# Payload scatters without clearings between them, and list 0 counted by two engines and ranked in three parts

## The edit

In `scatter_pool` the clearing of the idle tile and the wait for it are gone. In `sorts`, ScalarE does 25 of list 0's 49 counts and all 49 of lists 1 and 2, as sums of signs (a running total per block, from which VectorE takes differences). List 0's ranks come in three parts of 64, 144 and 624 columns. The block numbers of each list are kept in a tile of their own, and those of lists 1 and 2 are made by VectorE after the second and the third part of list 0's ranks.

```diff
@@ -35,7 +35,8 @@
 ET = 832
 AC = 16
 AR = 4
-EARLY = 208
+EARLY = (64, 208)
+SHARE = 25
 E1 = 131072
 FT = E1 // P
 AD = 64
@@ -65,7 +66,7 @@
 FIRST = 8
 FILL = 16
 PW = 4
-assert EM < ET and EL <= P and ET % AC == 0 and EARLY % AC == 0 and FT * P == E1 and NG0 % RING == 0 and NG0 % DRING == 0 and NG1 % RING == 0
+assert EM < ET and EL <= P and ET % AC == 0 and all(n % AC == 0 for n in EARLY) and FT * P == E1 and NG0 % RING == 0 and NG0 % DRING == 0 and NG1 % RING == 0
 
 
 class Chain:
@@ -151,7 +152,6 @@
         self.ones = kp("ones", [P, P])
         self.epsc = kp("epsc", [P, 1])
         self.rowid = kp("rowid", [P, 1])
-        self.idle = kp("idle", [P, P])
         self.giota = kp("giota", [P, GC])
         self.mean = kp("mean", [P, NB])
         self.rstd = kp("rstd", [P, NB])
@@ -222,7 +222,8 @@
         ctx, sb, ps, sem = self.scope()
         with ctx:
             key, oth = sb("key", [P, 3, FT], I32), sb("oth", [P, FT], I32)
-            hi, mask = sb("hi", [P, FT], BF16), sb("mask", [P, FT], BF16)
+            his, mask = sb("his", [P, 3, FT], BF16), sb("mask", [P, FT], BF16)
+            signs, edges, cum = sb("signs", [P, FT], BF16), sb("edges", [P, NB]), sb("cum", [P, 3, NB])
             posf, zero = sb("posf", [P, FT]), sb("zero", [P, FT])
             rank = ps("rank", [P, FT])
             turned = ps("turned", [1, GC * P])
@@ -243,6 +244,7 @@
                 sem(x) for x in ("s_pad", "s_sort", "s_tot", "s_pre", "s_gsum", "s_gturned", "s_zeroed", "s_lo0", "s_pos0",
                                  "s_lo", "s_var", "s_std"))
             s_key = [sem(f"s_key{n}") for n in range(3)]
+            s_hi, s_cum = sem("s_blocks"), sem("s_cum")
             ld = [sem(f"s_attr{j}") for j in range(AR)]
             done = sem.pool(AR)
             NC = ET // AC
@@ -268,8 +270,10 @@
                     pool.wait_ge(s_lo, c + 1)
                     if c == 0:
                         pool.wait_ge(s_pos0, 1)
-                    if c == EARLY // AC:
+                    if c == EARLY[0] // AC:
                         pool.wait_ge(s_pos0, 2)
+                    if c == EARLY[1] // AC:
+                        pool.wait_ge(s_pos0, 3)
                     for k in range(AC):
                         t = c * AC + k
                         pool.indirect_dma_start(
@@ -316,8 +320,24 @@
 
             @block.scalar
             def _(act):
+                def counts(n):
+
+                    cc = FT if n == 2 else ET
+                    act.wait_ge(s_hi, n + 1)
+                    before = SHARE + NB * (n - 1) if n else 0
+                    for b in range(NB if n else SHARE):
+                        if before + b:
+                            act.wait_ge(s_cum, before + b)
+                        nc.scalar.activation(signs[:, 0:cc], his[:, n, 0:cc], ACT.Sign, scale=-1.0, bias=edges[:, b:b + 1],
+                                             accum_out=cum[:, n, b:b + 1]).then_inc(s_cum, 1)
+
+                counts(0)
                 act.wait_ge(s_lo0, 1)
                 for c in range(NC):
+                    if c == EARLY[1] // AC:
+                        counts(1)
+                    if c == EARLY[1] // AC + 6:
+                        counts(2)
                     if c >= AR:
                         act.wait_ge(done[c % AR], 16 * AC * (c // AR))
                     nc.scalar.activation(rows[:, c % AR, :, ED], lo0[:, c * AC:(c + 1) * AC], ACT.Copy).then_inc(s_lo, 1)
@@ -347,9 +367,9 @@
 
                 c(v.tensor_tensor(lows[:, :], self.iota[:, :], self.rowid[:, 0:1].to_broadcast([P, P]), ALU.is_gt))
 
-                def ranks(lo, hi_, keep):
-
-                    mm, hh, rk = mask[:, lo:hi_], hi[:, lo:hi_], rank[:, lo:hi_]
+                def ranks(g, lo, hi_, keep):
+
+                    mm, hh, rk = mask[:, lo:hi_], his[:, g, lo:hi_], rank[:, lo:hi_]
                     for b in range(NB):
                         c(v.tensor_scalar(mm, hh, self.iota[:, b:b + 1], None, ALU.is_equal))
                         c(v.tensor_tensor_scan(rk, mm, none[:, lo:hi_], base[:, b:b + 1], ALU.add, ALU.add))
@@ -359,17 +379,29 @@
                             c.n = c.n + 1
                         c(v.copy_predicated(posf[:, lo:hi_], mm.bitcast(U16), rk))
 
+                c(v.tensor_scalar(edges[:, :], self.iota[:, 0:NB], 0.5, None, ALU.add))
+
+                def block_numbers(g):
+                    cc = FT if g == 2 else ET
+                    dve.wait_ge(s_key[g], 32)
+                    c(v.tensor_scalar(mi[:, 0:cc], key[:, g, 0:cc], 7, None, ALU.logical_shift_right))
+                    v.tensor_copy(his[:, g, 0:cc], mi[:, 0:cc]).then_inc(s_hi, 1)
+                    dve.wait_ge(s_hi, g + 1)
+
+                block_numbers(0)
                 for g in range(3):
                     cc, ng, ge = ET if g < 2 else FT, NGS[g], KS[g] * P
-                    kk, hh, mm, m2 = key[:, g, 0:cc], hi[:, 0:cc], mask[:, 0:cc], mi[:, 0:cc]
-                    dve.wait_ge(s_key[g], 32)
-                    c(v.tensor_scalar(m2, kk, 7, None, ALU.logical_shift_right))
-                    c(v.tensor_copy(hh, m2))
-
-                    for b in range(NB):
+                    kk, hh, mm, m2 = key[:, g, 0:cc], his[:, g, 0:cc], mask[:, 0:cc], mi[:, 0:cc]
+                    if g == 0:
+                        dve.wait_ge(s_hi, 1)
+                    signed = NB if g else SHARE
+                    for b in range(signed, NB):
                         c(v.tensor_scalar(mm, hh, self.iota[:, b:b + 1], None, ALU.is_equal, ALU.add,
                                           accum_out=tot[:, b:b + 1]))
-                    v.tensor_copy(base[:, :], tot[:, :]).then_inc(s_tot, 1)
+                    dve.wait_ge(s_cum, SHARE + NB * g)
+                    c(v.tensor_tensor(tot[:, 1:signed], cum[:, g, 1:signed], cum[:, g, 0:signed - 1], ALU.subtract))
+                    c(v.tensor_scalar(tot[:, 0:1], cum[:, g, 0:1], float(cc), None, ALU.add))
+                    v.tensor_scalar(tot[:, 0:signed], tot[:, 0:signed], 0.5, None, ALU.mult).then_inc(s_tot, 1)
                     if g == 0:
                         c(v.tensor_scalar(m2, kk, P - 1, None, ALU.bitwise_and))
                         v.tensor_copy(lo0[:, :], m2).then_inc(s_lo0, 1)
@@ -385,12 +417,14 @@
                     c(v.tensor_scalar(posf[:, 0:cc], zero[:, 0:cc], float(ng * ge + P), None, ALU.add))
 
                     if g == 0:
-                        for n, (a, z) in enumerate(((0, EARLY), (EARLY, ET))):
-                            ranks(a, z, n == 0)
+                        for n, (a, z) in enumerate(((0, EARLY[0]), EARLY, (EARLY[1], ET))):
+                            ranks(g, a, z, n < 2)
+                            if n:
+                                block_numbers(n)
                             v.tensor_scalar(pos0[:, a:z], posf[:, a:z], -1.0, None, ALU.add).then_inc(s_pos0, 1)
                             dve.wait_ge(s_pos0, n + 1)
                     else:
-                        ranks(0, cc, False)
+                        ranks(g, 0, cc, False)
                         c(v.tensor_scalar(self.pos[g][:, :], posf[:, 0:cc], -1.0, None, ALU.add))
 
                         c(v.tensor_scalar(m2, self.pos[g][:, :], P - 1, None, ALU.bitwise_and))
@@ -421,12 +455,12 @@
 
     def scatter_slots(self, sem, g, lo, hi):
 
-        return dict(g=g, lo=lo, hi=hi, done=sem.pool(2), idle=sem(f"s_idle{g}_{lo}"))
+        return dict(g=g, lo=lo, hi=hi, done=sem.pool(2))
 
     def scatter_pool(self, pool, s):
 
 
-        g, lo, hi, done, idle = s["g"], s["lo"], s["hi"], s["done"], s["idle"]
+        g, lo, hi, done = s["g"], s["lo"], s["hi"], s["done"]
         out = self.pay_sorted[g]
         last = pool.to_reg(out.shape[0] - 1)
         issued = [0, 0]
@@ -439,9 +473,6 @@
                 out=out, out_offset=bass.IndirectOffsetOnAxis(ap=self.pos[g][:, lo + n:lo + n + 1], axis=0),
                 in_=self.pay[g][:, lo + n, :], in_offset=None,
                 bounds_check=last, oob_is_err=False).then_inc(done[j], 16)
-            if n % 2:
-                pool.memset(self.idle[:, :], 0.0).then_inc(idle, 1)
-                pool.wait_ge(idle, n // 2 + 1)
         for j in range(2):
             if issued[j]:
                 pool.wait_ge(done[j], 16 * issued[j])
```

## The program it belongs to

```python
def reference(x, src, dst, edge_attr_32, ...):
    edge_index = stack([src, dst])                       # 106250 edges
    # edge features -> 64, mean over the edges of each source node (list 0: keys src)
    x = x + L0_gnn(layernorm(x), edge_index, edge_attr_32, ...)
    # 6 experts of 3 layers, the 2 best of each node
    x = x + L0_ffn(layernorm(x), ...)
    # 2 graph attention layers over the edges by dst (list 1: keys dst)
    x = x + L1_gnn(layernorm(x), ..., src, dst)
    # router = graph attention over 131072 other edges (list 2), then 4 experts
    x = x + L1_ffn(layernorm(x), ..., L1_ffn_edge_index)
    return x
```

## Where the time went without the edit

| what | before |
|---|---|
| time, median of 3 runs | 8173.12 us (8167.27 to 8198.01) |
| the profiled execution | 8179.65 us, span 8177.9 us |
| busy GpSimd (POOL) | 5852.7 us, 72% |
| busy VectorE (DVE) | 5392.1 us, 66% |
| busy TensorE (PE) | 4396.1 us, 54% |
| busy ScalarE (ACT) | 3584.6 us, 44% |
| payload scatters (L438) | 1856, 1857.5 us busy, 667.6 us idle just before them |
| attribute scatters (L275) | 832, 841.4 us busy, 389.2 us idle just before them |

### One profiled run, no edit

One profiled execution on the slowest core, in us unless ns is written; L12 is line 12 of the kernel. 1 busy time (PEld: TensorE's weight loads), 2 busy tenths in 40 slices (PEclk: granted clock), 3 DMA queues, 4 the chain that ended last, 5 costly groups with the idle time before them and its releaser, 6 DMA issues. The chain is left out here.

```text
span 8177.9 us, 116177 instructions
## 1 busy us (share of the span) xinstructions
PE 4396.1 (54%) x22490; PEld 2786.9 (34%) x22610; DVE 5392.1 (66%) x18777; ACT 3584.6 (44%) x11436; POOL 5852.7 (72%) x6709
## 2 busy tenths in 40 slices
PE   0000008915269992466666656666612677777768
PEld 0000007912135551344444434444411344444435
DVE  9999308913112221577777767777741899999987
ACT  0000003401012220277777547777721688888872
POOL 2777777777777777777777777777777777777750
PEclk9999999956589996699999979999966799999989
DMA  5111111200010000134434323444310211111113
GB/s 160 26 25 26 24 22 42 47 2 3 2 29 1 1 1 1 51 107 108 108 108 108 84 74 107 108 108 108 107 29 5 41 28 27 28 27 28 28 32 117
DMA packets 476255, 426.34 MB, mean 52 GB/s; under 512 B 269726, under 2 KB 409876, under 8 KB 475668
## 3 DMA queue, kind: packets, MB, share of 16 engines
q0 software_dynamic: 214016, 282.62, 15.0%
q1 hardware_dynamic: 224020, 120.13, 5.4%
q10 hardware_dynamic: 37632, 17.48, 0.9%
HBM read 341.50 MB, written 78.72 MB: 51 GB/s over the span
## 5 line engine op out<-in xcount | busy, mean ns | idle before, releaser
L438 POOL DMA_INDIRECT pay_sorted<-pay,pos x1856 | 1857.5, 1001 | 667.6 <-issue 291.9
L782 POOL DMA_INDIRECT G<-tab_gat,pay x1856 | 1788.9, 964 | 591.4 <-issue 559.0
L782 POOL DMA_INDIRECT G<-tab_rt,pay x1216 | 1154.4, 949 | 427.5 <-issue 298.0
L275 POOL DMA_INDIRECT attr_sorted<-rows,pos x832 | 841.4, 1011 | 389.2 <-issue 253.1
L856 PE MATMUL pU<-G,PM 128*128 128x257 f32 x3712 | 994.0, 391 | 2.5 <-DVE acc L1169 2.4
L802 PE MATMUL pA<-identb,G 128*20 128x128 bf16 (+1 forms) x3072 | 388.5, 226 | 943.8 <-DMA G<-tab_gat,pay 810.6
L901 ACT ACTIVATE aT<-pA 20x256 bf16<-20x256 bf16 (+1 forms) x1232 | 519.2, 421 | 527.3 <-PE pA L802 517.8
L1072 DVE TENSOR_REDUCE mt<-pW 128x4 f32<-128x2048 f32 x304 | 694.5, 2285 | 14.3 <-PE pW L820 12.9
L856 PEld LDWEIGHTS pU<-G,PM 128*128 128x128 f32 x3712 | 652.6, 196 | 59.0 <-ACT PM L953 3.0
L802 PEld LDWEIGHTS pA<-identb,G 128*20 128x20 bf16 (+1 forms) x3072 | 163.9, 92 | 1451.7 <-DMA G<-tab_gat,pay 1196.7
L323 ACT ACTIVATE rows<-lo 128x16 f32<-128x16 f32 x52 | 11.6, 229 | 1138.4 <-DMA attr_sorted<-rows,pos 1078.8
(11 more groups left out here) (327 smaller groups left out, 11639.2 us busy)
## 6 DMA issues: line engine op xcount, KB each, us to landing
pay_sorted<-pay,pos POOLq DMA_INDIRECT x1856, 2.1
G<-tab_gat,pay POOLq DMA_INDIRECT x1856
G<-tab_rt,pay POOLq DMA_INDIRECT x1216, 2.4
expert_parts<-pos SPq DMA_DIRECT2D x144, 128.0 KB, 1.7
yl<-expert_parts SPq DMA_DIRECT2D x36, 512.0 KB, 3.8
attr_sorted<-zattr SPq DMA_DIRECT2D x1, 16896.0 KB, 53.4
rows<-attr_sorted ACTq DMA_DIRECT2D x256, 66.0 KB
attr_sorted<-rows,pos POOLq DMA_INDIRECT x832, 2.2
```

The source lines that it names most:

```text
L275: pool.indirect_dma_start(out=self.attr_sorted, out_offset=bass.IndirectOffsetOnAxis(ap=pos0[:, t:t + 1], axis=0), in_=rows[:, j, k, :], i ...
L438: pool.indirect_dma_start(out=out, out_offset=bass.IndirectOffsetOnAxis(ap=self.pos[g][:, lo + n:lo + n + 1], axis=0), in_=self.pay[g][:, ...
L782: pool.indirect_dma_start(out=G[:, j, k, 0:R], out_offset=None, in_=table, in_offset=bass.IndirectOffsetOnAxis(ap=pay[:, g % (2 * PART), k ...
```

## Forecast, written ahead of the run

GpSimd's chain of indirect DMAs was taken to bound both changed pieces. Gains of 47 us (sorting), 93 us (edge sums and experts) and 45 us (remaining stages) sum to 185 us, so 7988 us, range 7935 to 8060 us.

## Measured

Change in run time: -2.7%.

| what | before | after |
|---|---|---|
| time, median | 8172.36 us (4 runs) | 7957.39 us (4 runs) |
| ratio to before | | 0.9731, interval 0.9711 to 0.9752 |
| profiled execution, span | 8177.9 us | 7956.2 us |
| busy GpSimd | 5852.7 us | 5646.5 us |
| first and last attribute scatter | 140.2 and 1233.6 us | 89.4 and 1181.5 us |

A forecast was written before the change was run, and what follows sets the result against it.

The forecast's parts named there:

- The main mechanism: Sorting stage and payload-scatter stages: GpSimd's chain of indirect DMAs bounds both pieces of the kernel that change.
- All three terms of the sum: Gains of 47 us in sorting, 93 us in edge sums and experts, 45 us in the remaining stages; sum 185 us.
- What a clearing costs: Payload scatters: 1.36 us each with clearings, 1.27 us without; 0.09 us for each of 1856, at most 167 us.
- The two long stages: Edge sums (384 scatters) and experts (654): only GpSimd still runs at the end, so their 93 us come whole.
- The short stages: Remaining 818 scatters, worth 74 us: GpSimd ends many stages, but TensorE and VectorE chains are near; 45 us counted.
- The sorting stage: Bringing the first attribute scatter forward brings the stage's end forward, if later ranks arrive in time; gain 47 us.
- The count's share: Sorting, list 0: 25 counts move to ScalarE at about VectorE's price, saving some 27 us.
- that of the shorter operations beside it: Sorting, first ranks cut from 208 to 64 columns: operations other than the scan save about 5 us more.
- Three parts in place of two: Sorting, smaller first rank part: put at 20 us, 15 us from the scan and about 5 us from other operations.
- That GpSimd would never wait for later ranks: Sorting: the second part of list 0's ranks is ready before GpSimd finishes 64 scatters; the third is also in time.
- The second part of the places: Sorting: 144 columns take an estimated 65 us, against 82 us in which GpSimd works off 64 scatters.
- The feared way to a slower kernel: Payload scatters crowd their queue at 1.40 us, costing 74 us against the 47 us, ending at 8200 us; chance of slower 0.02.

## Review

### Why the prediction was right, and where its terms were too small

The forecast was 7988 us, in a range of 7935 to 8060 us; measured were 7957.39 us. The main mechanism was right: GpSimd's chain sets the end of the stages. All three terms of the sum were too small, the one for the short stages because the forecast took other engines to be near behind where they weren't.

**The main cause.** GpSimd's chain of indirect DMAs ends the sorting stage and all 15 stages with payload scatters, so time taken off GpSimd there is time taken off the kernel. Without the 928 clearings it spent 175.6 us less on the payload scatters, and the stages that carry them became 176.0 us shorter, all of that; the sorting stage became 51.9 us shorter, as its first scatter came 50.8 us sooner. With the clearings put back into the changed kernel it took 8135.38 us, against 8172 us before; with only the clearings taken out of the old kernel it took 7999.02 us. That the cost is the time a clearing holds GpSimd, not its writes, the clearing of one column showed: 137 ns in place of 238 ns, and 8039.08 us, between the two. There GpSimd spent 81 us more than without clearings, and the stages became 81.2 us longer. (Clearing and wait were always put back together; what a wait alone costs is not shown.)

**What a clearing costs: right, and closer than its source allowed.** The forecast took 0.09 us per scatter from counts of instructions in windows (1.36 us with clearings, 1.27 us without). The whole trace gives 0.0946 us (175.6 / 1856). That it came so near is in part luck: a count in a 50 us window is good to one instruction in 55, some 0.02 us of 1.36 us, and the difference of two such counts was wanted. The starts in the timeline are the safer row: the median pair of scatters took 2.745 us with a clearing and 2.554 us without.

**The two long stages: right.** The edge sums and the experts, in which every other engine had stopped before GpSimd, were to give 93 us and gave 36.8 + 62.2 = 99.0 us, more because 0.09 us per scatter was a little too small: 1038 x 0.0946 = 98.2 us.

**The short stages: the step that missed most.** The forecast put 45 of a possible 74 us at the end, as TensorE's and VectorE's chains were said to be near. They weren't: in all 13 short stages of the kernel before, GpSimd's scatters ran on for 8 to 71 us behind the last instruction of any other engine. Two of their tails, before, in the adapter (the stage that adds the edge means to the node features) and in the tables of the second attention (windows: busy us and instructions of PE, PEld, DVE, ACT, POOL):

```profile
2055.00:2085.00 30.00, 0.00 (x0) 0.00 (x0) 0.00 (x0) 0.00 (x0) 23.60 (x34) 0.50 0.03 2
...
4768.00:4788.00 20.00, 0.00 (x0) 0.00 (x0) 0.00 (x0) 0.00 (x0) 15.65 (x23) 0.50 0.02 1
```

So the 13 short stages gave 77.0 us, of 818 x 0.0946 = 77.4 us: GpSimd ended every one of them. Only the adapter gave clearly less than its share (9.9 us for 148 scatters, where 14 were to be had), and no other engine was the reason: its scatters themselves took 1060 ns each in place of 1031 ns, 4.3 us in sum. Windows at the end of each short stage of the kernel before would have shown all this.

**The sorting stage: right, 5 us too small.** The count's share was sized well: ScalarE does a count in about 1.1 us (987 ns and the reading of its sum, partly overlapped), as VectorE does, and with only that half of the sorting change in place the first scatter came at 113.4 us in place of 140.2 us, 27 us. The scan over 64 columns took the 355 ns that were estimated from two longer ones. The mis-sized term was that of the shorter operations beside it: 5 us were allowed, but the masked copy alone fell from 377 to 219 ns, 49 x 158 ns = 8 us. Three parts in place of two were worth 24 us, not 20. That GpSimd would never wait for later ranks held: it waited once, ahead of the first scatter. The second part of the places came 64 us behind the first (65 were estimated), and GpSimd needed 82 us for the 64 scatters of the first.

**The feared way to a slower kernel did not come.** Without pauses the payload scatters were to crowd their queue and go at 1.40 us; they go at 1.28 us, each as long as before (median 0.97 us). The 1.40 us came from 143 scatters in 200 us of the sorting stage, and that was no pace of a crowded queue: 64 of them started in the first 100 us and 78 in the second, equally without pauses. In the first, ten took 1.5 to 2.9 us, eight of these 2.9 us, each beside a VectorE copy of 2.43 us into the payloads:

```profile
857.04 2.89 POOL L275 DMA_INDIRECT attr_sorted<-rows,pos  x1 [0.30 <-issue]
857.38 2.44 DVE L417 CAST pay<-key 128x1024 uint8<-128x1024 int32 x1
```

Such copies run only in the sorting stage, and the changed kernel shows the same eight long scatters beside them. That the copies are the reason is a reading of the trace; no run left them out.

**Added up:** 52 us in the sorting, 99 in the long stages and 77 in the short ones are 228 us; 6 us went the other way in stages that the change doesn't touch, which vary by more than that from run to run. That leaves 222 us between the two profiled executions, and 215 us between the medians. The forecast had 47 + 93 + 45 = 185 us.

**A rival that the traces answer.** One could credit the gain to memory traffic: GpSimd's clearings might have stood in VectorE's way. The Trainium skill, "SBUF — State Buffer", section "SBUF: two separate sides", says that a GpSimd operation and certain VectorE operations take one shared pair of ports in turn, each for its whole length. In the two long stages nothing of the gain is of that kind. In 300 us of the edge sums, with all engines busy, VectorE ran 1402 instructions with the clearings and 1392 without them (windows before and after):

```profile
1300.00:1600.00 300.00, 293.08 (x2201) 272.96 (x2202) 287.33 (x1402) 138.82 (x400) 235.52 (x320) 1.00 0.22 47
```

```profile
1300.00:1600.00 300.00, 293.62 (x2187) 272.72 (x2185) 288.78 (x1392) 137.32 (x398) 227.61 (x229) 1.00 0.22 45
```

VectorE's last instruction came 401.8 us after the first scatter of the edge sums before and 410.4 us after, in the experts 787.2 and 786.4 us. The computing didn't get faster; the tail behind it, in which GpSimd alone is busy, got shorter.

### What to carry to other kernels

Where one engine issues DMAs alone to the end of a stage, every instruction between them is paid for, even one that computes nothing: 0.19 us, 928 times (175.6 us). Find out stage by stage who ends last, by windows at the stage's end, before discounting a gain for neighbours that look busy. And an engine that waits for a whole list can often start on a small first part: size that part so that its work covers the next one's preparation (64 scatters of 1.28 us against 144 columns of ranks).

### What the runs showed of the hardware that was not expected

A clearing on GpSimd has a large fixed part: 137 ns for 128 x 1 against 238 ns for 128 x 128, that is 0.80 ns for a further column and some 136 ns for none. Of the 137 ns the kernel paid 87 ns (81 us over 928 clearings), as part of the clearing lies under the end of its scatter and the idle time behind it is shorter. The Trainium skill, "GPSIMD Engine Reference", gives 1.03 cycles per element for short loop bodies (section 3.1) and a clock of 1.2 GHz (section 1), an estimate of 0.86 ns per column; the trace agrees within a tenth from 1 to 128 columns. Beyond that it doesn't: the one clearing of 128 x 256 took 311 ns, 0.57 ns for each column above 128, and there the measurement counts.

The two attention stages, which no kernel here changes, took between 2377.6 and 2431.6 us in sum in the six profiled executions, while the payload stages of kernels with the same scatter loop repeated within some 3 us. The difference stands in GpSimd's gathers there: in the longest execution the 1856 gathers took 991 ns each in the mean, against 964 ns in the kernel before, 51 us in sum. What lengthens them was not tried and stays open.
